# Third attention's preparation: key products inside the normalisation's block, biases added by PE, sums brought out by ACT

## The chip, the cores and the metric

The kernel runs on one core of one Trainium2 chip. The metric is the device time of the whole kernel in microseconds, the median of several runs. The engines are TensorE (PE, with its weight loads shown apart as PEld), VectorE (DVE), ScalarE (ACT), GpSimd (POOL) and SyncE (SP), which issues most transfers. Each engine works through its own list of instructions in order, and they wait for each other by semaphores.

## The reference, cut to what matters

The network has four layers, each of a cross-attention and a feed-forward part, on 16 x 64 = 1024 tokens of 256 values. The change touches the attention of the third layer (its number is 2). Its input is the layer-normalised stream x, and a context `cond` that stays the same throughout:

```python
q  = (x @ Wq + bq).reshape(1, B * N, H, hd)          # H = 16 heads of hd = 16
kv = (cond @ Wkv + bkv).reshape(1, -1, 2, H, hd)
k, v = (kv[:, :, 0], kv[:, :, 1])
q = transpose(q * 1/sqrt(hd));  k = transpose(k);  v = transpose(v)
q = _fq_sym(q, axis=-1)      # s = max|x| / 127; round(x / s) * s, for every token and head
k = _fq_sym(k, axis=-1)
v = _fq_sym(v, axis=2)       # over all tokens
attn = softmax(q @ k^T);  attn = _fq_unsigned(attn);  out = attn @ v
return out @ Wp + bp
```

Every token attends to all 1024 tokens. Queries and keys are rounded to 8 bits with a step of their own for each token and head, values with a step for each of the 256 columns.

## The kernel before, in words

The kernel is a chain of blocks; every block gives each engine its part of the work and ends in a barrier of all engines. Ahead of the third attention stands the feed-forward part of layer 2 (`ffn1`, handed over as `before`), whose first lines also issue the attention's weights and biases (`Loads`, line 1834).

The layer normalisation (`layernorm`, lines 201 to 272) is a block of its own. DVE takes the statistics of the 8 token tiles (lines 220, 223, 226) in two halves, POOL the reciprocal root (244) and the shift (255, 258). ACT normalises the first four tiles (264), DVE the other four (229). PE transposes all eight (line 175, in `pe_transpose_tokens`) into PSUM banks 0 to 3, and ACT stores the transposes into `xT` (line 183) behind its normalising. SP only waits for the loads.

The preparation of the attention is the next block, in `attn2` from line 2639. On PE, for each of 8 token tiles, the query product (`xT` by `wq`) and the key product (`ctxT` by `wkv`) go into one PSUM bank (line 2645), then the value products, transposed, in four parts (2652). A float32 product of two row blocks of weights is four instructions. DVE brings queries and keys out of PSUM and adds both biases in one addition a tile (line 2723). Then, on queries and keys together (4096 values in a partition): the queries' scale (2726), the largest value in each token and head (2729), steps (2730), reciprocal (2731), multiplication (2733), rounding (2734). ACT copies the rounded queries three times into `parts` as bf16 (2688). DVE multiplies the keys by their steps (2738) and splits them into three bf16 parts with six casts (2741) and four subtractions (2746). PE turns 8 query tiles, then 8 key blocks, 8 transposes each (2669), alternating between PSUM banks 6 and 7, and ACT stores them to `qT` and `kT` (2694). SP swaps halves of the turned queries by four transfers (2710), after the fourth and the eighth store. DVE treats the values (2751 to 2759), PE turns them (2675), and ACT stores them (2701). POOL only clears the fourth part (2716).

The attention proper follows as a block of its own from line 2789: scores on PE, largest value on DVE (2865), exponential on ACT (2835), transposing transfers on SP (2825), products with the values on PE (2799). The diff changes there only where the query's step is read from. The order of the work in the two blocks around the change is the order in which the lines are written.

Of the kernel before, what the change touches and what calls it, by code (L numbers as in the profile page):

```python
# [24 lines left out]
P = 128  # L25
# [30 lines left out]
class Core:  # L56


    def __init__(self, nc, ctx, dram):
# [14 lines left out]
        self.rstd = self.sb(ctx, "rstd", [P, NT])  # L74
        self.again = self.sb(ctx, "again", [P, NT])
# [35 lines left out]
def start_loads(c):  # L111
# [4 lines left out]
    with nc.Block() as block:  # L116
# [10 lines left out]
        @block.vector  # L127
        def _(dve):
            nc.vector.memset(c.mhalf[:], -0.5).then_inc(consts, 1)

# [70 lines left out]
def layernorm(c, src, dst, dstT, eps=1e-5, clear=None, transfers=None, zeros=None, twice=False):  # L201
# [3 lines left out]
    with ExitStack() as st:  # L205
# [4 lines left out]
        with nc.Block() as block:  # L210
# [49 lines left out]
            @block.scalar  # L260
            def _(act):
                act.wait_ge(shift_ready, 1)
                for t in halves[0]:
                    nc.scalar.activation(dst[:, t, :], src[:, t, :], ACT.Identity, scale=c.rstd[:, t:t + 1],  # L264
                                         bias=c.shift[:, t:t + 1]).then_inc(norm_ready, 1)
                if dstT is not None:
                    act_store_transposed(c, act, dstT, transposed, stored)

            if dstT is not None:
                @block.tensor  # L270
                def _(pe):
                    pe_transpose_tokens(c, pe, dst, (norm_ready, late_ready), transposed)
# [2318 lines left out]
def attn2(c, before):  # L2591
# [13 lines left out]
    with ExitStack() as st:  # L2605
# [11 lines left out]
        loads = Loads(c, w)  # L2617
        before(c, loads)
        layernorm(c, c.resid, c.norm, c.xT, transfers=loads.wait)
# [4 lines left out]
        sq = c.sb(st, "sq", [P, NT, 2, H])  # L2624
        less = c.sb(st, "less", [P, NT, H])
        sv = c.sb(st, "sv", [P, 2, KC])
        with ExitStack() as inner:
            qk = c.sb(inner, "qk", [P, NT, 2, HID])
# [3 lines left out]
            inv = c.sb(inner, "inv", [P, NT, 2, H])  # L2632
            vT = c.sb(inner, "vT", [P, KC, TOK])
            vb = c.sb(inner, "vb", [P, KC, TOK], BF16)
            (chain_s, pool_s, qk_ready, qk_read, v_ready, vT_ready, vb_ready, parts_ready, turned, stored, v_turned,
             v_stored, query_parts, zeros_set) = (c.sem(inner, n) for n in (
                 "chain", "pool_chain", "qk_ready", "qk_read", "v_ready", "vT_ready", "vb_ready", "parts_ready",
                 "turned", "stored", "v_turned", "v_stored", "query_parts", "zeros_set"))
            with nc.Block() as block:
                @block.tensor  # L2640
                def _(pe):
                    for t in range(NT):
                        for s, (src, w_) in enumerate(((c.xT, wq[:, :, :]), (c.ctxT, wkv[:, :, 0:HID]))):
                            for k in range(KC):
                                last = nc.tensor.matmul(c.psum[:, t, s * HID:(s + 1) * HID],
                                                        src[:, k, t * P:(t + 1) * P], w_[:, k, :], start=k == 0,
                                                        stop=k == KC - 1)
                        last.then_inc(qk_ready, 1)
                    for n, (m, half) in enumerate((m, f) for m in range(KC) for f in range(2)):
                        pe.wait_ge(qk_read, n + 1)  # L2650
                        for k in range(KC):
                            last = nc.tensor.matmul(c.psum[:, n, :], wkv[:, k, HID + m * P:HID + (m + 1) * P],
# [3 lines left out]
                    for n in range(2 * NT):  # L2656
                        s, t = 1 - n // NT, n % NT
                        if t == 0:
                            pe.wait_ge(parts_ready, 1 if s else 2)
                            pe.wait_ge(query_parts, 3)  # L2660
                            pe.wait_ge(zeros_set, 2)
                        b = 6 + n % 2
                        if n >= 2:
                            pe.wait_ge(stored, n - 1)
                        dst = c.psum[:, b, :].bitcast(BF16)
                        for g in range(8):
                            block = (parts[:, 1, t, 2 * g:2 * g + 2, :, :].rearrange("p h f d -> p (h f d)") if s else
                                     key_parts[:, t // 2, 8 * (t % 2) + g].rearrange("p a f d -> p (a f d)"))
                            last = nc.tensor.transpose(dst[:, g * P:(g + 1) * P], block, c.identb[:])
                        last.then_inc(turned, 1)  # L2670
# [10 lines left out]
                def _(act):  # L2681
                    for m in range(KC):
                        act.wait_ge(v_ready, 2 * m + 2)
                        nc.scalar.activation(vT[:, m, :], c.psum[:, 2 * m:2 * m + 2, :].rearrange("p b n -> p (b n)"),
                                             ACT.Identity, bias=bv[:, m:m + 1]).then_inc(vT_ready, 1)
                    act.wait_ge(parts_ready, 1)
                    for f in range(3):
                        nc.scalar.activation(parts[:, 1, :, :, f, :],
                                             qk[:, :, 0, :].rearrange("p t (h d) -> p t h d", d=D),
                                             ACT.Copy).then_inc(query_parts, 1)  # L2690
                    for n in range(2 * NT):
                        s, t = 1 - n // NT, n % NT
                        act.wait_ge(turned, n + 1)
                        nc.scalar.activation(qT[:, 0, :, t * P:(t + 1) * P] if s else
                                             kT[:, 8 * (t % 2):8 * (t % 2) + 8, t // 2 * P:(t // 2 + 1) * P],
# [325 lines left out]
```

## Time and profile before

| | |
|---|---|
| time, three runs | 1777.42 us median (1773.03 to 1777.54) |
| time of the profiled execution | 1769.8 us |
| its span, from the first to the last instruction | 1768.0 us |
| PE busy, share of the span | 1434.3 us, 81% |
| DVE busy | 1050.7 us, 59% |
| ACT busy | 714.4 us, 40% |
| POOL busy | 526.3 us, 30% |
| mean clock granted to PE | 0.855 of full |
| normalisation before the third attention | 738.3 to 747.1 us |
| preparation of the third attention | 747.3 to 801.2 us |

The shares of the whole span are means over some twenty stages with different bounds. For this change only the two last rows of the table matter, 9 and 54 us of the span.

### The profile page before, as it was taken

What the parts mean: (1) busy time and instruction counts of PE and PEld (TensorE: products, weight loads), DVE (VectorE), ACT (ScalarE), POOL (GpSimd) and SP (SyncE); (2) the same over time, 40 slices, a digit from 0 to 9 for tenths busy, and PEclk for the clock granted to TensorE, in tenths of its full rate; (3) what the DMA queues carried; (4) which work ended last, traced back from release to release, by engine and by line L of the source; (5) the groups of instructions that cost most, each with busy time, mean ns of one, the idle gap of its engine ahead of it and who ended that gap; (6) DMA issues with size and microseconds to landing.
All of it is one profiled execution on the core that took longest, in us unless ns stands there. A gap on an engine that the chain in (4) does not pass through costs nothing. (4 is left out here: it accounts for less than half of the span.)

```text
span 1768.0 us, 24081 instructions
## 1 busy us (share of the span) xinstructions
PE 1434.3 (81%) x8078; PEld 990.7 (56%) x8078; DVE 1050.7 (59%) x2523; ACT 714.4 (40%) x1393; POOL 526.3 (30%) x760
## 2 busy tenths in 40 slices
PE   5999985599999759766777549848889999986697
PEld 3666654255555545442333337426678778874596
DVE  4676753522222253587888462668999898874223
ACT  3454541111111321149888312047667676641110
POOL 1121210000000010101111131558888898843111
PEclk8899996699999879885555559969999999987899
DMA  5000000322322001018999725401100010005482
GB/s 203 1 0 0 0 0 23 86 84 83 99 88 63 0 21 61 9 33 155 179 189 181 184 92 171 143 24 49 60 25 25 25 37 1 1 1 202 168 318 89
DMA packets 182094, 140.33 MB, mean 79 GB/s; under 512 B 143117, under 2 KB 161389, under 8 KB 179693
## 3 DMA queue, kind: packets, MB, share of 16 engines
q1 hardware_dynamic: 175980, 105.13, 24.1%
q0 software_dynamic: 5728, 33.95, 5.5%
q8 instruction: 54, 0.88, 0.2%
q14 instruction: 44, 0.35, 0.1%
q10 hardware_dynamic: 288, 0.00, 0.0%
HBM read 94.09 MB, written 9.31 MB: 58 GB/s over the span
## 5 line engine op out<-in xcount | busy, mean ns | idle before, releaser
L2283 POOL TENSOR_SCALAR qs<-qs,neg_mean,rstdh 128x128 f32<-128x128 f32 x384 | 217.6, 580 | 3.4
L869 PE MATMUL psum<-xT,wgu 128*128 128x512 f32 x384 | 175.1, 600 | 2.2 <-PEq L817 2.2
L2865 DVE TENSOR_REDUCE m<-psum 128x1 f32<-128x1024 f32 x128 | 151.8, 1220 | 29.0 <-PE psum L2789 26.9
L2835 ACT ACTIVATE pi<-psum,nb,sq 128x1024 uint16<-128x1024 f32 x128 | 153.0, 1200 | 21.5 <-POOL nb L2853 20.5
L244 POOL TENSOR_TENSOR rstd<-ve,mhalf 128x4 f32<-128x4 f32 x16 | 16.4, 1024 | 484.9 <-DVE ve L226 484.9
L902 DVE TENSOR_TENSOR hT<-psum,silu 128x512 f32<-128x512 f32 x48 | 33.2, 691 | 184.0 <-ACT silu L892 184.0
L892 ACT ACTIVATE silu<-psum 128x512 f32<-128x512 f32 x48 | 28.7, 597 | 217.7 <-PE psum L869 217.7
L869 PEld LDWEIGHTS psum<-xT,wgu 128*128 128x128 f32 x384 | 73.9, 193 | 76.0 <-issue 73.6
L2789 PE MATMUL psum<-kT,qT 64*128 64x512 bf16 x256 | 76.3, 595 | 26.3 <-ACT pi L2835 23.3
L1803 POOL TENSOR_TENSOR rstdh<-veh,mhalf 128x4 f32<-128x4 f32 x40 | 40.3, 1007 | 187.3 <-DVE veh L1712 187.3
L175 PE MATMUL psum<-ident,norm 128*128 128x128 f32 x144 | 34.4, 429 | 74.2 <-ACT norm L264 65.1
L2853 POOL TENSOR_SCALAR nb<-m,less 128x1 f32<-128x1 f32 x128 | 33.8, 264 | 200.9 <-DVE m L2865 200.9
L2279 POOL TENSOR_TENSOR rstdh<-veh,mhalf 128x12 f32<-128x12 f32 x32 | 74.2, 2317 | 57.3 <-DVE veh L2346 57.3
L880 PE MATMUL psum<-wd,hT 128*128 128x256 f32 x384 | 90.9, 379 | 0.4 <-DVE hT L907 0.4
L880 PEld LDWEIGHTS psum<-wd,hT 128*128 128x128 f32 x384 | 72.9, 190 | 30.7 <-issue 22.5
L2332 DVE BATCH_NORM_STATS2 st<-qs 128x6 f32<-128x128 f32 x384 | 80.1, 275 | 13.6 <-ACT qs L2169 13.6
L2799 PEld LDWEIGHTS psum<-v,pT 128*128 128x128 bf16 x1024 | 37.2, 105 | 89.0 <-DMA pT<-pi 70.3
L2086 PE MATMUL psum<-wq,xq 128*128 128x512 f32 x256 | 71.4, 422 | 9.6 <-DVE xq L2308 9.3
L2137 PE MATMUL psum<-wp,attnT 128*128 128x256 f32 x512 | 73.3, 297 | 3.6 <-DVE attnT L2308 3.6
L2799 PE MATMUL psum<-v,pT 128*128 128x16 bf16 x1024 | 48.7, 177 | 32.0 <-DMA pT<-pi 30.5
L2169 ACT ACTIVATE qs<-psum 128x512 f32<-128x512 f32 x96 | 56.7, 600 | 41.9 <-PE psum L2086 26.8
L2137 PEld LDWEIGHTS psum<-wp,attnT 128*128 128x128 f32 x512 | 66.7, 196 | 11.5 <-issue 9.7
(375 smaller groups left out, 3215.1 us busy)
## 6 DMA issues: line engine op xcount, KB each, us to landing
experts<-in_L_w SPq DMA_DIRECT2D x16, 608.0 KB, 6.3
wgu<-in_L_gu SPq DMA_DIRECT2D x30, 256.0 KB, 2.6
by_row<-L_comb SPq DMA_DIRECT2D x16, 384.0 KB, 4.2
by_row<-L_comb SPq DMA_DIRECT2D x16, 256.0 KB, 4.1
raw<-in_L_wproj SPq DMA_DIRECT2D x8, 512.0 KB, 3.5
L_outs<-xg SPq DMA_DIRECT2D x31, 128.0 KB, 2.8
wd<-in_L_dn SPq DMA_DIRECT2D x24, 128.0 KB, 2.5
L_wq<-in_L_wq SPq DMA_DIRECT2D x1, 2048.0 KB, 7.8
```

The lines of the kernel that those rows point to most:

```text
L869: last = nc.tensor.matmul(c.psum[:, 2 * half + side, :], wgu[:, u, k, side * P:(side + 1) * P], c.xT[:, k, half * HALF:(half + 1) * HALF], ...
L880: last = nc.tensor.matmul(c.psum[:, 4 + 2 * half + q // 2, q % 2 * HID:(q % 2 + 1) * HID], hT[:, half, q * P:(q + 1) * P], wd[:, u, :], st ...
L2086: last = nc.tensor.matmul(ps[:, bank, :], xq[:, XQ[s], k, tile], w_[:, low, k, :], start=k == 0 and low == 0, stop=k == KC - 1 and low == 1)
L2137: last = nc.tensor.matmul(ps[:, bank, 0:HID], attnT[:, h, :], weights.wp[:, x % 2, low, h, :], start=h == 0 and low == 0, stop=h == 7 and ...
L2169: nc.scalar.activation(dst, ps[:, place["P", n, j] % 2, :], ACT.Copy).then_inc(evacuated, 1)
L2279: chain.after(g.tensor_tensor(rstd[:, n % 2, :], ve[:, n % 2, :], mhalf[:], ALU.pow))
L2283: last = g.tensor_scalar(part, part, neg_mean[:, n % 2, col:col + 1], rstd[:, n % 2, col:col + 1], ALU.add, ALU.mult)
L2332: chain.add(g.bn_stats(st6[:, 4 * ((1, 2, 0)[j]) + h, :], qs[:, slot(n, (1, 2, 0)[j]), h * HD:(h + 1) * HD]))
L2789: last = nc.tensor.matmul(c.psum[:, 2 * ((i * H + h) % 3) + f, :], qT[rows, int(h % 2 != f), h // 2, i * P:(i + 1) * P], kT[rows, h, :], s ...
L2799: last = nc.tensor.matmul(c.psum[:, 6, h * D:(h + 1) * D], pT[:, h % RING2, k * P:(k + 1) * P], v[:, k, h * D:(h + 1) * D], start=k == 0, ...
L2835: nc.scalar.activation(pi[:, h % RING2, :], c.psum[:, 2 * ((i * H + h) % 3):2 * ((i * H + h) % 3) + 2, :].rearrange("p b n -> p (b n)"), A ...
L2865: g.tensor_reduce(m[:, h:h + 1], c.psum[:, 2 * ((i * H + h) % 3):2 * ((i * H + h) % 3) + 2, :], XY, ALU.max).then_inc(max_ready, 1)
```

## The change

The key products are given their own function. Those of the first four tiles are computed by PE at the start of the normalisation's block, into PSUM banks 4 and 5; ACT brings them out before it normalises. The other four key tiles are computed first in the preparation's block, then the queries, then the values. The biases of keys and queries are no longer added by DVE: PE adds each with one more product, of a row of ones (`ones`, one partition) by the bias row, into the same sum. ACT, not DVE, copies the sums from PSUM, two tiles at a time. DVE works on keys alone and then on queries alone; the queries' scale goes into the steps. Two of the three bf16 copies of the queries come from DVE's rounding, one from ACT. The keys are split in two halves. PE turns four query tiles, eight key blocks and four query tiles, in separate pairs of banks.

```diff
@@ start_loads: DVE
             nc.vector.memset(c.mhalf[:], -0.5).then_inc(consts, 1)
+            nc.vector.memset(c.ones[:], 1.0).then_inc(consts, 1)
@@ layernorm
             @block.scalar
             def _(act):
+                if act_first is not None:
+                    act_first(act)
                 act.wait_ge(shift_ready, 1)
...
                 @block.tensor
                 def _(pe):
+                    if pe_first is not None:
+                        pe_first(pe)
                     pe_transpose_tokens(c, pe, dst, (norm_ready, late_ready), transposed)
@@ attn2
+        def key_products(pe, tiles):
+            for t in tiles:
+                at = c.psum[:, 4 + t // 2, t % 2 * HID:(t % 2 + 1) * HID]
+                for k in range(KC):
+                    nc.tensor.matmul(at, c.ctxT[:, k, t * P:(t + 1) * P], wkv[:, k, 0:HID], start=k == 0, stop=False)
+                last = nc.tensor.matmul(at, c.ones[:], bias[0:1, 1, :], start=False, stop=True)
+                if t % 2:
+                    last.then_inc(k_ready, 1)
+
+        def keep_keys(act, b):
+            act.wait_ge(k_ready, b + 1)
+            nc.scalar.activation(kraw[:, 2 * b:2 * b + 2, :], c.psum[:, 4 + b, :].rearrange("p (t n) -> p t n", t=2),
+                                 ACT.Copy).then_inc(k_read, 1)
+
+        def pe_first(pe):
+            loads.wait(pe)
+            key_products(pe, range(0, NT // 2))
+
+        def act_first(act):
+            for b in range(2):
+                keep_keys(act, b)
+
         before(c, loads)
-        layernorm(c, c.resid, c.norm, c.xT, transfers=loads.wait)
+        layernorm(c, c.resid, c.norm, c.xT, transfers=loads.wait, pe_first=pe_first, act_first=act_first)
@@ attn2, preparation: PE
+                    key_products(pe, range(NT // 2, NT))
                     for t in range(NT):
-                        for s, (src, w_) in enumerate(((c.xT, wq[:, :, :]), (c.ctxT, wkv[:, :, 0:HID]))):
-                            for k in range(KC):
-                                last = nc.tensor.matmul(c.psum[:, t, s * HID:(s + 1) * HID], ...
-                        last.then_inc(qk_ready, 1)
+                        at = c.psum[:, t // 2, t % 2 * HID:(t % 2 + 1) * HID]
+                        for k in range(KC):
+                            nc.tensor.matmul(at, c.xT[:, k, t * P:(t + 1) * P], wq[:, k, :], start=k == 0, stop=False)
+                        last = nc.tensor.matmul(at, c.ones[:], bias[0:1, 0, :], start=False, stop=True)
+                        if t % 2:
+                            last.then_inc(q_ready, 1)
...
+                    for t in range(4):
+                        turn_queries(t)     # waits for query_parts 3; banks 0, 1
+                    for n in range(NT):
+                        turn_keys(n)        # waits for keys_split 1, 2; banks 2, 3
+                    for t in range(4, NT):
+                        turn_queries(t)
@@ ACT
+                    for b in range(2, 4):
+                        keep_keys(act, b)
+                    for b in range(4):
+                        act.wait_ge(q_ready, b + 1)
+                        nc.scalar.activation(qraw[:, 2 * b:2 * b + 2, :], ..., ACT.Copy).then_inc(q_read, 1)
                     for m in range(KC):
                         act.wait_ge(v_ready, 2 * m + 2)
...
-                    act.wait_ge(parts_ready, 1)
-                    for f in range(3):
-                        nc.scalar.activation(parts[:, 1, :, :, f, :], ..., ACT.Copy).then_inc(query_parts, 1)
+                    act.wait_ge(query_parts, 1)
+                    nc.scalar.activation(parts[:, 1, :, :, 2, :], parts[:, 1, :, :, 0, :], ACT.Copy).then_inc(query_parts, 1)
...
@@ SP
-                        sp.wait_ge(stored, 4 * half + 4)
+                        sp.wait_ge(q_stored, 4 * half + 4)
@@ DVE
-                    for t in range(NT):
-                        dve.wait_ge(qk_ready, t + 1)
-                        g.tensor_tensor(qk[:, t], ..., bias[:], ALU.add).then_inc(qk_read, 1)
-                    chain.after(g.tensor_scalar(qk[:, :, 0, :], qk[:, :, 0, :], D ** -0.5, None, ALU.mult))
...
+                    for half in range(2):
+                        part = slice(4 * half, 4 * half + 4)
+                        dve.wait_ge(k_read, 2 * half + 2)
+                        chain.add(g.tensor_reduce(sk[:, part], keys[:, part], X, ALU.max, apply_absolute_value=True))
+                    chain.join()
+                    # steps, reciprocal, multiplication, rounding, multiplication by the steps: keys alone
+                    dve.wait_ge(q_read, 4)
+                    chain.after(g.tensor_reduce(sq[:], queries, X, ALU.max, apply_absolute_value=True))
+                    chain.after(g.tensor_scalar(steps, steps, D ** -0.5 * (1 / 127.0), 1e-8, ALU.mult, ALU.max))
+                    chain.after(g.reciprocal(inverse, steps))
+                    chain.add(g.tensor_scalar(less[:], sq[:], -1.0, None, ALU.mult))
+                    chain.after(g.tensor_scalar(inverse, inverse, D ** -0.5, None, ALU.mult))
+                    chain.after(g.tensor_tensor(flat, flat, bc(inverse, [P, NT * H, D]), ALU.mult))
+                    for f in range(2):
+                        g.tensor_scalar(parts[:, 1, :, :, f, :], queries, ROUND, ROUND, ALU.add, ALU.subtract
+                                        ).then_inc(query_parts, 1)
+                    for s in range(2):      # the halves of the keys
+                        # six casts and four subtractions of half the size as before
+                        dve.sem_inc(keys_split, 1)
@@ attention proper: ACT
-                                         ACT.Exp, scale=sq[:, i, 0, h:h + 1], bias=nb[:, h:h + 1],
+                                         ACT.Exp, scale=sq[:, i, h:h + 1], bias=nb[:, h:h + 1],
```

## Rows read from the trace of the kernel before

**Rows 1.** Stages: PE, PEld, DVE, ACT, POOL busy us (instructions), granted clock, DMA share, GB/s.
```profile
747.30:762.00 14.70, 14.64 (x66) 12.66 (x67) 5.39 (x8) 0.00 (x0) 3.55 (x2) 1.00 0.00 1
```

**Rows 2.** Timeline, loads and normalisation: start us, us, engine, line, operation, count, idle before.
```profile
659.90 0.43 SPq L1834 DMA_DIRECT2D L_wkv<-in_L_wkv  x1
...
738.30 1.41 DVE L220 BATCH_NORM_STATS2 stats<-resid 128x6 f32<-128x256 f32 x4 [0.32 <-PEq L402]
...
742.04 2.08 ACT L264 ACTIVATE norm<-resid,shift,rstd 128x256 f32<-128x256 f32 x4 [13.21 <-POOL shift L258]
...
742.70 3.72 PE L175 MATMUL psum<-ident,norm 128*128 128x128 f32 x16 [11.03 <-ACT norm L264]
...
745.75 1.30 ACT L183 ACTIVATE xT<-psum 128x512 f32<-128x512 f32 x2 [0.26 <-PE psum L175]
...
747.36 1.10 PE L2645 MATMUL psum<-L_wq,xT 128*128 128x256 f32 x4 [0.94 <-PEq L210]
```

**Rows 3.** Timeline, the preparation's products and DVE's work behind them.
```profile
761.25 7.03 PE L2652 MATMUL psum<-ctxT,L_wkv 128*128 128x512 f32 x16
...
762.17 1.23 DVE L2726 TENSOR_SCALAR qk<-qk 128x2048 f32<-128x2048 f32 x1
...
763.43 4.42 DVE L2729 TENSOR_REDUCE sq<-qk 128x256 f32<-128x4096 f32 x1
...
768.22 1.75 DVE L2731 RECIPROCAL inv<-sq 128x256 f32<-128x256 f32 x1
...
776.98 5.51 ACT L2688 ACTIVATE parts<-qk 128x2048 bf16<-128x2048 f32 x3 [7.55 <-DVEq L2735]
777.04 2.29 DVE L2738 TENSOR_TENSOR qk<-qk,sq 128x2048 f32<-128x2048 f32 x1
779.36 1.29 DVE L2741 CAST parts<-qk 128x1024 bf16<-128x1024 f32 x2
780.69 2.36 DVE L2746 TENSOR_TENSOR qk<-qk,parts 128x1024 f32<-128x1024 f32 x2
```

**Rows 4.** Timeline, turning and storing, to the preparation's end.
```profile
782.59 1.86 PE L2669 MATMUL psum<-identb,parts 128*128 128x128 bf16 x16 [14.32 <-issue]
...
783.64 1.94 ACT L2694 ACTIVATE qT<-psum 128x1024 bf16<-128x1024 bf16 x2 [1.15 <-PE psum L2669]
...
788.26 1.22 DVE L2751 TENSOR_REDUCE sv<-vT 128x1 f32<-128x1024 f32 x1 [0.15 <-DVE parts L2741]
...
791.91 7.45 ACT L2694 ACTIVATE kT<-psum 128x1024 bf16<-128x1024 bf16 x8
...
793.85 0.68 DVE L2759 TENSOR_SCALAR vb<-vT 128x1024 bf16<-128x1024 f32 x1
...
799.16 2.03 ACT L2701 ACTIVATE v<-psum 128x1024 bf16<-128x1024 bf16 x2
```

**Rows 5.** First attention, products of 128 and of 64 rows; last, L1604 alone: min/median/max.
```profile
168.99 0.50 PE L1569 MATMUL psum<-kT,qT 128*128 128x64 f32 x3
169.42 1.14 PE L1604 MATMUL psum<-probsT,v 64*128 64x256 f32 x8
170.49 1.13 PE L1547 MATMUL psum<-L_wk,src 128*128 128x512 f32 x2
...
L1604 PE MATMUL psum<-probsT,v x16: 376/376/481, 169.4 to 177.3; 64*128 64x256 f32 x16
```

**Rows 6.** Short windows, columns as in Rows 1; the clock is the number before the last two.
```profile
735.00:736.00 1.00, 0.00 (x0) 0.00 (x0) 0.96 (x2) 0.00 (x0) 0.00 (x0) 0.95 0.00 0
...
746.00:747.00 1.00, 0.42 (x3) 0.17 (x1) 0.00 (x0) 0.89 (x2) 0.00 (x0) 0.93 0.00 0
...
594.00:595.00 1.00, 0.13 (x1) 0.16 (x1) 0.05 (x1) 0.56 (x1) 0.00 (x0) 0.50 0.00 0
599.00:600.00 1.00, 1.00 (x3) 0.43 (x2) 0.00 (x0) 0.75 (x1) 0.00 (x0) 0.82 0.00 0
...
788.00:790.00 2.00, 1.80 (x17) 1.39 (x16) 1.74 (x5) 1.88 (x2) 0.00 (x0) 0.50 0.42 92
```

More of the change, by code:

```diff
@@ L74, in __init__ @@
         self.rstd = self.sb(ctx, "rstd", [P, NT])
+        self.ones = self.sb(ctx, "ones", [1, P])
         self.again = self.sb(ctx, "again", [P, NT])
@@ L198, in _, with layernorm @@
                 act_store_transposed(c, act, dst, transposed, stored)
-def layernorm(c, src, dst, dstT, eps=1e-5, clear=None, transfers=None, zeros=None, twice=False):
+def layernorm(c, src, dst, dstT, eps=1e-5, clear=None, transfers=None, zeros=None, twice=False, pe_first=None, act_first=None):
     nc, halves = c.nc, (range(0, NT // 2), range(NT // 2, NT))
@@ L2685, in _ @@
                                              ACT.Identity, bias=bv[:, m:m + 1]).then_inc(vT_ready, 1)
-                    act.wait_ge(parts_ready, 1)
-                    for f in range(3):
[L2688 to L2695, printed above, removed]
-                                             c.psum[:, 6 + n % 2, :].bitcast(BF16).rearrange("p (g n) -> p g n", g=8),
-                                             ACT.Copy).then_inc(stored, 1)
+                    act.wait_ge(query_parts, 1)
@@ new lines, in _, with store_queries @@
+                    nc.scalar.activation(parts[:, 1, :, :, 2, :], parts[:, 1, :, :, 0, :], ACT.Copy).then_inc(query_parts, 1)
+                    def store_queries(t):
+                        act.wait_ge(q_turned, t + 1)
+                        nc.scalar.activation(qT[:, 0, :, t * P:(t + 1) * P], c.psum[:, t % 2, :].bitcast(BF16).rearrange(
+                            "p (g n) -> p g n", g=8), ACT.Copy).then_inc(q_stored, 1)
+                    for t in range(4):
+                        store_queries(t)
@@ L2698, in _ @@
+                    for n in range(NT):
+                        act.wait_ge(k_turned, n + 1)
+                        nc.scalar.activation(kT[:, 8 * (n % 2):8 * (n % 2) + 8, n // 2 * P:(n // 2 + 1) * P],
+                                             c.psum[:, 2 + n % 2, :].bitcast(BF16).rearrange("p (g n) -> p g n", g=8),
+                                             ACT.Copy).then_inc(k_stored, 1)
+                    for t in range(4, NT):
+                        store_queries(t)
                     pb = c.psum[:, 4:6, :].bitcast(BF16)
@@ L2728, in _ @@
-                    steps, inverse = sq[:].rearrange("p t s h -> p (t s h)"), inv[:].rearrange("p t s h -> p (t s h)")
-                    chain.after(g.tensor_reduce(steps, flat, X, ALU.max, apply_absolute_value=True))
+                    keys = kraw[:].rearrange("p t (h d) -> p t h d", d=D)
+                    queries = qraw[:].rearrange("p t (h d) -> p t h d", d=D)
+                    steps, inverse = sk[:].rearrange("p t h -> p (t h)"), inv[:, 0]
+                    for half in range(2):
+                        part = slice(4 * half, 4 * half + 4)
+                        dve.wait_ge(k_read, 2 * half + 2)
+                        chain.add(g.tensor_reduce(sk[:, part], keys[:, part], X, ALU.max, apply_absolute_value=True))
@@ L2737, in _ @@
-                    keys = qk[:, :, 1, :].rearrange("p t (h d) -> p t h d", d=D)
-                    chain.after(g.tensor_tensor(keys, keys, bc(sq[:, :, 1, :], [P, NT, H, D]), ALU.mult))
-                    for f in range(3):
-                        for a in range(2):
-                            chain.add(g.tensor_copy(key_parts[:, :, :, a, f, :], keys[:, 4 * a:4 * a + 4]))
-                        chain.join()
-                        if f < 2:
+                    flat = kraw[:].rearrange("p t (h d) -> p (t h) d", d=D)
@@ L2747, in _ @@
                             chain.join()
-                    dve.sem_inc(parts_ready, 1)
+                            if f < 2:
+                                for a in range(2):
+                                    at = keys[:, 4 * a + 2 * s:4 * a + 2 * s + 2]
+                                    chain.add(g.tensor_tensor(at, at, key_parts[:, 2 * s:2 * s + 2, :, a, f, :],
+                                                              ALU.subtract))
+                                chain.join()
```

77 lines of the change are left out of this document (41 added, 36 removed).

## Prediction, made before the changed kernel was run

> **What bounds the kernel now.** I read the table of stages first, to find which engine carries the preparation of the third attention (747.3 to 801.2 us). From 747.3 to 762.0 PE is busy 14.64 of 14.70 us at full clock, 2.4 GHz [rows 1]: the key and query products are its bound, and DVE only follows. Then I read the timeline. The block before, the normalisation, runs 738.3 to 747.1: statistics on DVE, normalising on ACT from 742.04, transposes on PE from 742.70, stores on ACT up to 747.06 [rows 2]; PE has nothing to do for 11.03 us before its first transpose. After the products DVE alone carries the path: scale, largest value, reciprocal, scaling, rounding [rows 3]; ACT waits until 776.98 to copy the queries, and PE until 782.59 to turn them. From 783.64 on ACT is the bound: sixteen stores without a pause worth naming, then two of values, end at 801.19 [rows 4]. So there are three bounds in a row, PE, DVE, ACT, and the preparation takes 801.2 - 747.3 = 53.9 us. All of it is on the path, since every block ends in a barrier.
>
> **The bias product, the edit on which the sum turns.** 64 product instructions take from 747.36 to 761.25, 0.217 us each [rows 2, 3]; a token tile of keys or of queries is 4 of them, 0.87 us. After the change every tile gets one more product, of one row (ones) by 256 columns: 2 more instructions. The trace has no product of one row. Its own price lies between 0 and the 0.43 us of one with all rows; I take 0.43, since the products with 64 rows take 0.376 us each for the same 256 columns, as full ones do [rows 5], and keep 0. The Trainium skill (TensorE: Matmul & The Clock Gate, Step-by-step) says that the row count doesn't matter to the timing of a weight load; by it the price would be the 0.43 as well.
>
> Then there is the change between products of all rows and of few. In the first attention PE goes from full products to products of 64 rows and back. The last score product began at 169.22 (three in 0.50 us at a pitch of 0.11, each 0.275 long); the next began at 169.42 and its first took 0.481 us in place of 0.376 [rows 5]: 0.09 + 0.105 = 0.20 us lost. On the way back, the 64-row stream ends at about 170.39, the next product starts at 170.49, and the two take 1.13 us where two of 512 columns take 2 x 0.427 + 0.17 = 1.02: 0.20 us lost again. If a product of one row is set up like one of 64, a tile pays 2 x 0.20 = 0.40 us. Bounds: 0 (the one row is treated as a full product) and 0.5 (the weight load for one row hides nothing at all). I take 0.40, the nearest row. So a tile costs 0.87 + 0.43 + 0.40 = 1.70 us, twice what it did.
>
> The rule behind it, which speaks against this change: the Trainium skill (TensorEngine Tiling (Array Packing), Tiling Modes, Key Properties) says that changing the tiling mode drains TensorE. By that rule the tile costs 1.70 us and the forecast below holds; if one row were no mode of its own it would cost 1.30, which is the first rival. The trace agrees with the rule for 64 rows (0.20 us each way); it has no case with one row.
>
> **The normalisation's block.** The weights and biases were issued at 659.9 and the lines behind it [rows 2], 78 us earlier, so the new wait on them costs nothing. PE starts key products when the block starts, about 738.3. But its clock had fallen to half (1.2 GHz) at 735.95, 4.3 us after its last product [rows 6]. It came back 3.4 us after the first transposes here (742.70 to 746.1), and elsewhere 4.5 us after dense products had begun (0.13 us of PE in the window to 595, and 0.82 granted from 599 to 600) [rows 2, 6]. I take 4.5. At half rate a tile is 6 x 0.43 + 2 x 0.27 = 3.1 us (0.27 is an estimate: the drain doubled, the rest as before). In 4.5 us 1.45 tiles are done, the other 2.55 take 4.3 us: the last ends near 747.2. Behind that wait stand, on ACT, the two stores of keys and then the normalising of the first half; on PE, the transposes. ACT's last store of keys ends 0.16 + 0.65 us later, at 748.0, and the normalising starts 6.0 us later than at 742.04. The tail behind it (742.04 to 747.06) runs with transposes at full rate, which gives back 0.5. DVE's half of the normalising had 2 us to spare and waits for nobody. **Block: +5.5 us.** Bounds: +3.4 if PE has full clock at once, +9.6 if it stays at half for all four tiles.
>
> **The preparation's block, from its own start.** PE: 12 tiles x 1.70 = 20.4 us, all sums in PSUM at 20.7. (Before, the two kinds of product ended at 14.1.) ACT's last store of queries, 0.6 us as a store of the transposes takes, ends at 21.3. The keys are done on DVE well before: their last store is at 7.7, then largest value 1.1, reciprocal 0.9, two multiplications of 2.3, rounding 1.2, small ones: 15.8. That work and the eight additions of biases are hidden or gone; what hides the keys is PE's query products, and without these (bias product for nothing) DVE would set 15.8 itself.
> DVE then treats the queries alone, 2048 elements where it had 4096: largest value 4.42 / 2 = 2.2, steps 0.25, reciprocal 1.75 / 2 = 0.9, two small ones 0.45, multiplication 2.3, the first rounding into bf16 1.3 (a cast of 1024 took 0.65), with gaps 7.6: 28.9 [rows 3]. ACT's one copy takes 1.85 (5.51 / 3): 30.8, and PE turns the first query there. Before, that was at 782.59 - 747.3 = 35.3. The value products end at 27.7 on PE and their stores at 28.9: just in time, ahead of ACT's copy.
> Then DVE rounds once more (30.2) and splits keys in two halves. Each has the six casts and four subtractions at half size, (3.9 + 4.7) / 2 plus the fixed part of ten more instructions, 4.8: 35.0 and 39.8. ACT stores four queries from 31.4 to 35.3 (8 in 8.27 us before), four key blocks to 39.4 and stands still until the second half is turned, 40.4; then 4 x 0.93 for keys [rows 4], 4 x 0.97 for queries, 2 x 1.02 for values: 50.1. The values' rounding ends 6.3 us after the last cast (788.26 to 794.53), at 46.1, and PE has them turned before ACT gets there, so it is off the path. SP's second pair of swaps now leaves at 48.1, after the first waits of its queue; the scores need them only for the fifth tile, and the pT transfers behind them start 3.4 us into the next block. Cost 0, bound +1.
> **Block: 50.1 - 53.9 = -3.8 us.** Without the drain (12 x 0.40) it would be -8.6.
>
> The memset of `ones` lies beside the first transfers, cost 0. The scale of the exponent is the same column in another tile, cost 0.
>
> **Sum.** 5.5 - 3.8 = +1.7 us. The profiled execution has a span of 1768.0 and a time of 1769.8, so its changed kernel would take 1771.5; the median of the runs shown, 1777.42, is 0.4% above it, and on that scale the forecast is **1779.1 us**.
>
> **Rivals.** *No drain for one row.* The tile costs 1.30 us. Block one is +3.8, block two -8.6: -4.8, **1772.6 us**. For it: nothing in the trace has one row. If the bias product itself is also cheap (0), the queries are ready when DVE has finished the keys, and a further microsecond goes. Against it: the 64-row products pay in both directions.
> *The clock doesn't return while the bias products run.* In the turning of the queries PE worked from 782.59 with short gaps and still had 1.2 GHz at 790 [rows 4, 6]: 7 us of work with gaps didn't bring it back. The same would happen from 738.3 if drains and one-row products count like those gaps. Place: the normalisation's block. Price: four tiles at 3.1 us, +9.6 there, -3.8 later: +5.8, **1783.2 us**. It decides from the point at which the clock returns later than 9 us after the first key product. If the preparation also begins at half, its 12 tiles cost 1.4 us more each, +17: 1800 us. Against it: here transposes that had waited for ACT brought the clock back in 3.4 us.
> *The clock falls again between key products and preparation.* PE idles about 2.5 us in pieces before the block ends. A fall there costs the first tiles of the block up to 2.5 us: within the forecast's own range.
>
> **Chances.** Forecast 0.55, own range 1775 to 1783; no drain 0.18; clock stays at half 0.27 (of it 0.07 for the large loss). 0.3% of this kernel is 5.3 us, about what a measurement can tell from nothing. Faster needs less than 1772.1: half of the second case, with some weight for terms of the forecast that I made too large (bias product, splitting): 0.17. Slower needs more than 1782.7: most of the third case and the tail of the first: 0.28. Same: 0.55. The range reaches from 1771 (no drain) to 1788 (clock late) and leaves out the large loss.
>
> **What would show it.** Drain: in the key and query products the start of one tile to the next is 1.70 us at full clock, not 1.30. Clock: the one-microsecond windows from 738 on turn from 0.50 to 1.00 near 743. Block one: the first normalising on ACT near 748.0 where it was 742.04. Order of the path: DVE idle for about 5 us ahead of the largest value of the queries, released by ACT's store, then ACT idle about 1 us before the fifth key store. Block two about 50 us long. The prediction is wrong if tiles take 1.30 us, if the normalising starts before 746 or after 751, or if the preparation's end is set by the values.

## The result

The changed kernel takes 1779.42 us (median of 20 runs, 1775.88 to 1787.63), the kernel before 1775.84 in the same sessions (20 runs, 1769.79 to 1780.22). The medians differ by 3.6 us. The ratio that is worked out over all of these runs is 1.0026, with a 95% interval of 1.0016 to 1.0037, which is 4.6 us slower, 2.8 to 6.6. This is clear of zero, and small: under 0.4% even at the upper end. The spans of the profiled executions are 1768.0 and 1775.8 us.

Most of that span's difference stands in the two blocks that the change touches. From the first statistics of the normalisation to the first clear of the preparation, and from there to the load of the exponential's table with which the attention begins, the timelines give:

| block | before | changed | difference |
|---|---|---|---|
| normalisation | 738.30 to 747.32: 9.02 us | 739.29 to 757.89: 18.60 us | +9.58 |
| preparation | 747.32 to 801.46: 54.14 us | 757.89 to 808.23: 50.34 us | -3.80 |
| both | 63.16 us | 68.94 us | +5.78 |

Another 0.99 us stands before these blocks and 1.0 behind, where the code is the same; stages elsewhere differ by as much from one execution to another. Two more executions of the changed kernel gave 18.60 and 50.32, 18.60 and 50.33 us: the blocks repeat to 0.02 us.

The timeline of the changed kernel in the normalisation's block (start us, us, engine, line, operation, count, idle before), which answers to [rows 2]:

```profile
739.29 2.05 PE L2634 MATMUL psum<-L_wkv,ctxT 128*128 128x256 f32 x4 [6.64 <-PEq L408]
...
742.41 2.08 PE L2634 MATMUL psum<-L_wkv,ctxT 128*128 128x256 f32 x4
...
744.42 1.22 PE L2635 MATMUL psum<-bias,ones 1*128 1x256 f32 x2
745.57 1.35 PEld L2634 LDWEIGHTS psum<-L_wkv,ctxT 128*128 128x128 f32 x4 [0.65 <-issue]
745.57 2.08 PE L2634 MATMUL psum<-L_wkv,ctxT 128*128 128x256 f32 x4
...
751.98 0.60 ACT L2641 ACTIVATE kraw<-psum 128x512 f32<-128x512 f32 x1 [5.71 <-PE psum L2635]
752.48 2.07 ACT L268 ACTIVATE norm<-resid,shift,rstd 128x256 f32<-128x256 f32 x4
753.12 3.87 PE L177 MATMUL psum<-ident,norm 128*128 128x128 f32 x16 [1.17 <-ACT norm L268]
```

A key tile, from 742.41 to 745.57, takes 3.16 us. The normalising on ACT starts 13.19 us after the block's first instruction, where it was 3.74 [rows 2], and ACT waits for PE just before. The windows show why the tiles are so long (busy us and counts of PE, PEld, DVE, ACT, POOL, then granted clock, DMA share, GB/s):

```profile
742.00:746.00 4.00, 4.00 (x9) 2.11 (x8) 2.55 (x11) 0.33 (x1) 1.86 (x4) 0.50 0.00 0
746.00:750.00 4.00, 4.00 (x9) 2.34 (x9) 0.00 (x0) 0.27 (x1) 0.00 (x0) 0.50 0.00 0
750.00:754.00 4.00, 2.83 (x8) 1.15 (x7) 0.00 (x0) 2.02 (x5) 0.00 (x0) 0.50 0.00 0
754.00:757.00 3.00, 2.99 (x14) 2.29 (x12) 0.00 (x0) 2.22 (x5) 0.00 (x0) 0.50 0.00 0
757.00:758.00 1.00, 0.07 (x1) 0.10 (x1) 0.06 (x1) 0.60 (x1) 0.11 (x1) 0.82 0.00 0
758.00:778.00 20.00, 20.00 (x72) 11.53 (x72) 9.37 (x7) 2.99 (x5) 3.44 (x2) 1.00 0.00 0
```

PE had half clock for all four key tiles and for the transposes behind them. Full clock came back between 757 and 758, as the block ended. The preparation's products then ran at full clock:

```profile
757.93 1.10 PE L2634 MATMUL psum<-L_wkv,ctxT 128*128 128x256 f32 x4 [0.94 <-PEq L212]
...
759.59 1.13 PE L2634 MATMUL psum<-L_wkv,ctxT 128*128 128x256 f32 x4
760.65 0.29 PEld L2635 LDWEIGHTS psum<-bias,ones 1*128 1x128 f32 x2 [0.33 <-issue]
760.65 0.69 PE L2635 MATMUL psum<-bias,ones 1*128 1x256 f32 x2
761.27 0.73 PEld L2634 LDWEIGHTS psum<-L_wkv,ctxT 128*128 128x128 f32 x4 [0.33 <-issue]
761.27 1.13 PE L2634 MATMUL psum<-L_wkv,ctxT 128*128 128x256 f32 x4
...
778.86 2.29 DVE L2798 TENSOR_REDUCE sq<-qraw 128x128 f32<-128x2048 f32 x1 [5.10 <-ACT qraw L2734]
...
788.38 1.89 PE L2698 MATMUL psum<-identb,parts 128*128 128x128 bf16 x16 [3.12 <-ACT parts L2741]
789.45 1.94 ACT L2745 ACTIVATE qT<-psum 128x1024 bf16<-128x1024 bf16 x2 [1.12 <-PE psum L2698]
...
798.37 1.94 ACT L2752 ACTIVATE kT<-psum 128x1024 bf16<-128x1024 bf16 x2 [1.16 <-PE psum L2709]
```

From 759.59 to 761.27 a tile takes 1.68 us. Four product instructions of all rows stream in 0.87 us at the pitch of [rows 2, 3], two of one row in 0.43; the other 0.38 are lost at the two changes, half on each side: the four full products take 1.06 us up to the next start (759.59 to 760.65), the two of one row 0.62 (760.65 to 761.27). DVE waits 5.10 us for the queries. The first query is turned 30.5 us into the block, where it was 35.3 [rows 4], and ACT waits 1.16 us for the second half of the keys.

### The profile page after: what moved, and what is told of

The parts are those of the page before. It is cut to its first block and busy times, and to the rows that moved or that the text cites. A ratio compares the mean times of both kernels' runs of the same rounds, so it can differ in the third digit from the quotient of the medians.

```text
span 1775.8 us, 24160 instructions
## 1 busy us (share of the span) xinstructions
PE 1451.8 (82%) x8110; PEld 994.4 (56%) x8110; DVE 1049.7 (59%) x2533; ACT 715.7 (40%) x1399; POOL 524.5 (30%) x760
## 5 line engine op out<-in xcount | busy, mean ns | idle before, releaser
L2143 PEld LDWEIGHTS psum<-wp,attnT 128*128 128x128 f32 x512 | 67.4, 197 | 12.6 <-issue 10.8
```

What stands on the lines that cost most here:

```text
L2143: last = nc.tensor.matmul(ps[:, bank, 0:HID], attnT[:, h, :], weights.wp[:, x % 2, low, h, :], start=h == 0 and low == 0, stop=h == 7 and ...
```

## The experiments

All are edits of the changed kernel, and ratios are to the kernel before. Theory A: the price is the change between products of one row and of all rows, twice a tile, and PE comes into its tiles at half clock and doesn't leave it while such tiles run. Theories B and C are named where they stand. "Blocks" are the two lengths as above, normalisation and preparation.

**e1, bias products with all rows.** The bias stands in every partition, so that the identity times it gives the same sums.

```diff
-nc.tensor.matmul(at, c.ones[:],  bias[0:1, 1, :], start=False, stop=True)   # and for the queries
+nc.tensor.matmul(at, c.ident[:], bias[:, 1, :],   start=False, stop=True)
```

> The bias products use all 128 rows (identity by the bias, which stands in every partition) instead of one row; all else as in the changed kernel. Theory A (each product of one row between products of all rows costs two changes of about 0.2 us, and these gaps also kept the clock at half in the normalisation's block): a tile takes 1.30 us in the preparation instead of 1.69, the preparation's block 45.4 us instead of 50.1, and the clock returns 3 to 7 us after the first key product, so that the normalisation's block takes about 13 us instead of 18.3. In all 9 to 10 us less than the changed kernel, some 5 less than before. Theory B (what costs is that there are more instructions on PE, and their rows don't matter): tiles stay at 1.69 us and both blocks as they are. Theory C (drains as in A, but the clock stays at half in the normalisation's block for another reason): preparation 45.4, normalisation's block about 16.

Ratio 0.9957 (0.9941 to 0.9972), blocks 12.53 and 45.84 us. The timeline of e1 in the normalisation's block, PE's products and ACT's first wait:

```profile
739.37 2.05 PE L2634 MATMUL psum<-L_wkv,ctxT 128*128 128x256 f32 x4 [6.65 <-PEq L408]
...
744.18 1.03 PE L2634 MATMUL psum<-L_wkv,ctxT 128*128 128x256 f32 x4
...
745.47 1.03 PE L2634 MATMUL psum<-L_wkv,ctxT 128*128 128x256 f32 x4
...
746.97 0.60 ACT L2641 ACTIVATE kraw<-psum 128x512 f32<-128x512 f32 x1 [1.99 <-PE psum L2635]
```

and its windows over the same stretch:

```profile
740.00:743.00 3.00, 3.00 (x9) 2.37 (x8) 2.90 (x16) 0.00 (x0) 1.36 (x3) 0.50 0.03 8
743.00:744.00 1.00, 1.00 (x5) 0.82 (x4) 0.29 (x3) 0.00 (x0) 0.67 (x2) 0.64 0.00 0
744.00:747.00 3.00, 2.93 (x14) 2.25 (x12) 1.39 (x4) 0.63 (x2) 0.44 (x1) 1.00 0.00 0
```

As many instructions, as many columns, but a tile is 1.29 us (744.18 to 745.47) at full clock, and the clock was back 4.3 us after the first product. Both halves of theory A hold; B (the number of instructions) and C (the clock stays for another reason) fall. A tile with a bias product of one row costs 0.39 us more than one with all rows (1.68 against 1.29). That this is the changes and not a slow product of one row is what e7 shows.

**e2, no bias products.** The biases of queries and keys are left out of the sums.

```diff
-last = nc.tensor.matmul(at, c.ones[:], bias[0:1, 1, :], start=False, stop=True)   # and for the queries
```

> The changed kernel without the bias products: the biases of the third attention's queries and keys are left out of the sums. Theory A: a tile takes 0.87 us, the clock returns within the key products of the normalisation's block, this block takes about 11 us, and the preparation is bound by the keys' work on DVE, 44 to 45 us: about 13 us less than the changed kernel. Theory B gives the same here. Theory C (clock stays at half there anyway): the normalisation's block takes 12.5 us. If the order of the work in itself were at fault, the kernel would still not be faster than before.

Ratio 0.9938 (0.9922 to 0.9954), blocks 10.84 and 42.48 us. The order of the work in itself, the moved key tiles included, is worth 9.8 us in the two blocks. The normalisation's block is 1.8 us longer than before even so: ACT still normalises behind its stores of keys. The preparation came out 2 us shorter than expected, because I had taken the keys' work on DVE to end at 15.8 us; without the wait for the last keys it ends at 12.7.

**e3, keys not moved.** All eight key tiles in the preparation.

```diff
-layernorm(c, c.resid, c.norm, c.xT, transfers=loads.wait, pe_first=pe_first, act_first=act_first)
+layernorm(c, c.resid, c.norm, c.xT, transfers=loads.wait)
...
-key_products(pe, range(NT // 2, NT))
+loads.wait(pe)
+key_products(pe, range(NT))
...
-for b in range(2, 4):      # ACT
+for b in range(4):
     keep_keys(act, b)
```

> All eight key tiles are computed in the preparation's block, with the one-row bias products; nothing is put before the normalisation. Theory A (the move costs more than it saves, since the four tiles run at half rate and ACT holds the normalising back behind them): the normalisation's block is back at 8.8 us, the preparation grows by 4 x 1.69 to 56.8: about 2.8 us less than the changed kernel, 2.9 more than before. Rival (the key products are hidden in the normalisation's block and only the bias products cost): as slow as the changed kernel or up to 6.7 us slower.

Ratio 1.0019 (1.0002 to 1.0036), blocks 9.00 and 57.48 us: 66.48, 2.5 less than in the changed kernel and 3.3 more than before. The move costs 9.60 us in one block and saves 7.14 in the other (four tiles of 1.69 are 6.74). The ratios of the two kernels overlap; it is the blocks that tell them apart.

**e4, biases by DVE.** No bias products and no copies on ACT; four key tiles stay ahead of the transposes on PE.

```diff
-last = nc.tensor.matmul(at, c.ones[:], bias[0:1, 1, :], start=False, stop=True)   # and for the queries
-layernorm(..., pe_first=pe_first, act_first=act_first)
+layernorm(..., pe_first=pe_first)
@@ DVE, for two tiles of keys at a time; the queries alike
+dve.wait_ge(k_ready, b + 1)
+g.tensor_tensor(kraw[:, 2 * b:2 * b + 2, :], c.psum[:, 4 + b, :].rearrange("p (t n) -> p t n", t=2),
+                bias[:, 1:2, :].to_broadcast([P, 2, HID]), ALU.add).then_inc(k_read, 1)
```

> No bias products, and ACT brings nothing out: DVE adds the biases while it brings the sums out of PSUM, two tiles in one addition. The four key tiles stay at the head of PE's work in the normalisation's block, but ACT's normalising no longer stands behind them. Theory A: the normalisation's block takes 9 to 10 us (PE is free for the transposes at 5.7 us), the preparation about 44.6 (the queries' work starts 5.4 us earlier than in the changed kernel): 14 us less than the changed kernel and 8 to 9 less than before. Theory C: the block takes 11 us. If DVE's eight additions cost what the copies on ACT saved, 50 us for the preparation.

Ratio 0.995 (0.9933 to 0.9968), blocks 8.68 and 44.34 us. The timeline of PE in e4:

```profile
740.51 5.87 PE L2634 MATMUL psum<-L_wkv,ctxT 128*128 128x256 f32 x16 [6.64 <-PEq L408]
746.22 1.91 PE L177 MATMUL psum<-ident,norm 128*128 128x128 f32 x16
749.23 3.69 PE L2634 MATMUL psum<-L_wkv,ctxT 128*128 128x256 f32 x16 [1.10 <-PEq L212]
752.75 7.07 PE L2677 MATMUL psum<-L_wq,xT 128*128 128x256 f32 x32
```

Four key tiles cost 5.7 us of PE, and the transposes behind them take 1.91 us in place of 3.72 [rows 2]. The clock is up by then (granted 0.54 from 744 to 745, 1.00 from 745 on), and ACT's four tiles are nearly normalised when PE gets to them; in e1, at full clock but in step with ACT's normalising, the same transposes take 2.78 us, and in e6, without waits but at half clock, 3.67. The block is 0.3 us shorter than before, and the key products in it are free. This is what the change could have been; it is faster than both kernels.

**e5, clock kept.** Five products, whose result nobody reads, on PE in the block before.

```diff
@@ add_gated, for the second layer's feed-forward part
+@block.tensor
+def _(pe):
+    for _ in range(5):
+        nc.tensor.matmul(c.psum[:, 0, :], c.ident[:], c.ctxT[:, 0, 0:HALF], start=True, stop=True)
```

> The changed kernel with five products of 512 columns (their result is not used) on PE in the block before the normalisation, where PE had nothing to do; they end before DVE does. They keep PE's clock at full until the key products begin. Theory A (the key products in the normalisation's block are dear because they run at half rate; with one-row products between them the clock doesn't come back): tiles take 1.69 us there too, the normalising on ACT starts 7.6 us after the block's start instead of 13.2, the block takes 12.5 to 13 us instead of 18.6, the preparation stays at 50.3: 6 us less than the changed kernel, level with before. Rival (the block is long for another reason, or the clock falls during these products whatever came before): 18.6 us.

Ratio 0.9995 (0.998 to 1.001), blocks 12.51 and 50.75 us. The timeline of PE in e5:

```profile
736.95 4.53 PE L413 MATMUL psum<-ctxT,ident 128*128 128x512 f32 x10 [1.65 <-PEq L316]
741.94 1.10 PE L2640 MATMUL psum<-L_wkv,ctxT 128*128 128x256 f32 x4 [0.47 <-PEq L408]
...
743.60 1.13 PE L2640 MATMUL psum<-L_wkv,ctxT 128*128 128x256 f32 x4
...
745.28 1.13 PE L2640 MATMUL psum<-L_wkv,ctxT 128*128 128x256 f32 x4
```

The tiles, changes and all, take 1.68 us here, and the block is 6.09 us shorter. So the clock alone was worth 6.1 us of the loss, and the rival that the clock falls during these products whatever came before is out. But it did fall behind them. The windows of e5, from the end of the key products (748.72) to the end of the transposes:

```profile
749.00:750.00 1.00, 0.10 (x1) 0.10 (x2) 0.00 (x0) 1.00 (x3) 0.00 (x0) 0.89 0.00 0
750.00:753.00 3.00, 3.00 (x14) 2.39 (x15) 0.00 (x0) 2.45 (x6) 0.00 (x0) 0.50 0.00 0
753.00:754.00 1.00, 0.55 (x4) 0.31 (x2) 0.00 (x0) 0.96 (x2) 0.00 (x0) 0.90 0.00 0
```

From 749.8 to 753.2 PE had half clock again, so that the transposes took 3.65 us here too. The fall came 1.1 us after the last of these products; in the kernel before, ahead of the same block, it came 4.3 us after the last product.

**e6, ACT's stores of keys behind its normalising.**

```diff
-if act_first is not None:
-    act_first(act)
 act.wait_ge(shift_ready, 1)
 for t in halves[0]:
     nc.scalar.activation(dst[:, t, :], ..., ACT.Identity, ...).then_inc(norm_ready, 1)
+if act_first is not None:
+    act_first(act)
```

> The changed kernel with ACT's two stores of keys behind its four normalisings. Theory A (PE, not ACT's order, holds the block: it is busy with key products until 12.6 us after its start): the normalising is back at 3.7 us, but the transposes start only at 12.7, then run without gaps; the block takes 17 us instead of 18.6, in all 1.5 us less than the changed kernel. Rival (ACT's order alone is at fault): the block goes back to about 10 us, 8 us less.

Ratio 1.0114 (1.0092 to 1.0137), blocks 17.16 and 67.80 us. The normalisation's block behaved as theory A said. The preparation took 17.5 us more, which I had not expected here. It is no chance of one execution: all six took 1791.25 us or more, and the slowest of the changed kernel's twenty took 1787.63. The windows of e6:

```profile
738.00:750.50 12.50, 12.50 (x25) 6.58 (x25) 5.10 (x22) 2.67 (x5) 2.47 (x4) 0.50 0.01 2
750.50:755.00 4.50, 3.66 (x17) 3.26 (x16) 0.00 (x0) 2.98 (x5) 0.00 (x0) 0.50 0.00 0
755.00:793.00 38.00, 37.90 (x73) 20.18 (x73) 9.43 (x7) 2.98 (x5) 3.55 (x2) 0.50 0.00 0
793.00:797.00 4.00, 4.00 (x5) 1.76 (x6) 3.28 (x3) 0.60 (x1) 0.00 (x0) 0.51 0.00 0
797.00:800.00 3.00, 3.00 (x8) 1.33 (x7) 2.90 (x5) 1.11 (x1) 0.00 (x0) 1.00 0.00 0
```

For 38 us PE shows as busy 37.90 us at half clock, through the last four key tiles and all query tiles. Full clock came only at 797, 4 us into the value products (from 792.91), which are dense. The same instructions ran at full clock throughout in the changed kernel's preparation, where they had begun at full clock. Why the transposes ahead of them brought the clock back in the changed kernel and not here (750.49 to 754.16, without a wait) stays open.

**e7, one bias product for two tiles**, of 512 columns and one row, ahead of the products. The bias row stands twice in its tile for that.

```diff
+if t % 2 == 0:
+    nc.tensor.matmul(c.psum[:, 4 + t // 2, :], c.ones[:], bias[0:1, 1].rearrange("p r n -> p (r n)"),
+                     start=True, stop=False)
 for k in range(KC):
-    nc.tensor.matmul(at, ..., start=k == 0, stop=False)
-last = nc.tensor.matmul(at, c.ones[:], bias[0:1, 1, :], start=False, stop=True)
+    last = nc.tensor.matmul(at, ..., start=False, stop=k == KC - 1 and t % 2 == 1)
```

> One bias product of one row and 512 columns for two tiles, ahead of their products, in place of two of 256 columns: the same columns, half as many changes between one row and all rows. Theory A (the changes cost): 1.48 us a tile in the preparation instead of 1.69, its block 2.4 us shorter (47.9); in the normalisation's block about 1.3 us less if the clock stays at half, and 4 more if it comes back. Theory B (a one-row product streams slowly, the changes cost nothing): 1.69 us a tile, nothing changes.

Ratio 1.0029 (1.0014 to 1.0045), blocks 16.84 and 53.86 us. Two query tiles at full clock in e7, and two key tiles at half:

```profile
757.82 2.04 PE L2635 MATMUL psum<-bias,ones 1*128 1x512 f32 x2 [0.94 <-PEq L212]
759.79 3.78 PE L2637 MATMUL psum<-L_wkv,ctxT 128*128 128x256 f32 x8
763.51 2.07 PE L2635 MATMUL psum<-bias,ones 1*128 1x512 f32 x2
...
772.20 1.12 PE L2680 MATMUL psum<-bias,ones 1*128 1x512 f32 x2
773.25 1.99 PE L2682 MATMUL psum<-L_wq,xT 128*128 128x256 f32 x8
775.17 1.12 PE L2680 MATMUL psum<-bias,ones 1*128 1x512 f32 x2
```

At full clock two tiles take 2.97 us (772.20 to 775.17), 1.48 each, where they took 3.37: half the changes, half their price, with as many columns of one row as before. The instructions of one row are halved in number too, but the loss is not theirs alone: it stands in equal parts on both sides, 0.2 us in the 1.05 from 772.20 to 773.25 and 0.2 in the 1.92 from there to 775.17. So the price lies at the changes, and a product of one row streams as fast as one of all rows, 0.43 us for 256 columns. At half clock two tiles take 5.69 us (757.82 to 763.51) against 6.31, and the normalisation's block is 1.8 us shorter. The gain in the preparation did not come. The windows show the clock:

```profile
752.00:753.00 1.00, 0.32 (x1) 0.00 (x0) 0.00 (x0) 0.64 (x2) 0.00 (x0) 0.94 0.00 0
...
755.00:756.00 1.00, 1.00 (x7) 1.00 (x8) 0.00 (x0) 0.95 (x2) 0.00 (x0) 0.76 0.00 0
756.00:769.00 13.00, 12.06 (x25) 6.52 (x23) 1.22 (x1) 1.84 (x4) 3.55 (x2) 0.50 0.00 0
769.00:770.00 1.00, 1.00 (x3) 0.29 (x2) 0.04 (x1) 0.60 (x1) 0.00 (x0) 0.91 0.00 0
```

It came back at 752.1, when the key products of the first block were about to end, and fell at 755.5, during the transposes. So the preparation began at half clock: its four key tiles took 11.4 us where two times 2.97 would be 5.9. The clock rose at 769.1, as these tiles ended, and all query tiles ran at full clock. This is a smaller case of e6.

**e8, as e4, with all eight key tiles in the preparation.**

```diff
-layernorm(..., pe_first=pe_first)
+layernorm(...)
...
-key_products(pe, range(NT // 2, NT))
+loads.wait(pe)
+key_products(pe, range(NT))
```

> As e4_dve_bias (biases by DVE out of PSUM), but all eight key tiles in the preparation. Theory A (the move is worth something once the key products are dense): the normalisation's block stays at 9.0, the preparation takes 3 us more than in e4_dve_bias (47.3 instead of 44.3), so that this is 6 to 7 us less than before. Rival (the gain of e4_dve_bias is the order of DVE's work alone, PE's early tiles give nothing): 44 to 45 us, as fast as e4_dve_bias.

Ratio 0.9946 (0.9925 to 0.9967), blocks 9.01 and 48.12 us: 57.13, against 53.02 in e4. In the trace the move saves 4.1 us once the key products are dense. The times don't tell e4 and e8 apart (0.995 and 0.9946, each uncertain by 0.2%); whether the 4 us reach the end of the kernel stays open.

**The changed kernel twice more**, for its trace:

> The changed kernel once more, for its trace alone. If the clock of PE comes back at another point from one execution to the next, the normalisation's block takes 12 to 19 us and the preparation 50 to 68 us here (in e6_key_stores_behind it took 67.8 with the same products); if it always comes back with the transposes, 18.6 and 50.3 again.

> As r1_changed_again, one more execution: 18.6 and 50.3 us for the two blocks if the clock comes back with the transposes each time, up to 68 for the preparation if it does not.

Both times 18.60 us, then 50.32 and 50.33. The clock returned with the transposes each time, at 758.0 and 757.8, half a microsecond before the preparation. What came out in e6 did not come out here in three traces. The times of these two single executions were 1779.80 and 1779.86 us, and a single one of the kernel before beside them took 1767.09.

Put together (us):

| | biases | key tiles moved | normalisation | preparation | both |
|---|---|---|---|---|---|
| before | DVE | no | 9.02 | 54.14 | 63.16 |
| e8 | DVE | no | 9.01 | 48.12 | 57.13 |
| e4 | DVE | four | 8.68 | 44.34 | 53.02 |
| e3 | PE, one row | no | 9.00 | 57.48 | 66.48 |
| changed | PE, one row | four | 18.60 | 50.34 | 68.94 |
| e1 | PE, all rows | four | 12.53 | 45.84 | 58.37 |

The order of the work gains 6.0 us (before to e8), the move 4.1 more (e8 to e4), and the bias products of one row with their copies on ACT cost 15.9 (e4 to changed), of which 10.6 are the changes of rows and the clock (e1 to changed). In the times e1 is 7.6 us faster than the kernel before (5.0 to 10.5), where its two blocks give 4.8; what makes up the rest is not shown.

## Why the prediction was right or wrong

The time came out where it was forecast, 1779.42 us for 1779.1, and that is luck. The sum had one term wrong, and in the blocks it was the second rival that came true. The sum was set on 1777.42 us, the median of three runs, where twenty gave 1775.84: this 1.6 us too much made up for most of the 1.9 us by which the sum fell short of the medians' difference of 3.6. By its own signs the prediction was wrong in its mechanism: the normalising was not to start after 751, and it started at 752.48, which is 751.5 when both kernels are counted from the start of this block.

- *The tile.* Forecast 1.70 us at full clock and 3.1 at half; measured 1.68 and 3.16. The row of the 64-row products of the first attention [rows 5] gave the price of the one-row product's changes to within 0.01 us a change. e1 and e7 show that it is the changes. By the Trainium skill (TensorEngine Tiling (Array Packing), Tiling Modes, Key Properties) a change of mode drains TensorE; this case agrees, for one row as for 64, with 0.2 us each way. That a product of one row is a mode of its own is inferred from this price; no record names the mode.
- *The normalisation's block.* Forecast +5.5, measured +9.58: the step that failed is "I take 4.5", the time after which the clock comes back. It didn't come back for 12.6 us of key products. The bound that I had written for it, +9.6, is what happened, and e5 shows the term by itself: with the clock up for the key products, the same block is 12.51 us, +3.5, where the bound for full clock at once was +3.4. For dense products, or a bias product of all rows, 4.5 us was about right (4.3 in e1, 4.4 in e2 and e4); I applied it to products with changes of rows between them, though [rows 4, 6] showed seven us of work with gaps at half clock.
- *The order on ACT.* The prediction had the normalising wait behind the stores of keys, and it did, at 752.48. e6 shows that moving the stores alone brings the normalising back to 3.74 us and the block down by only 1.4: PE holds it.
- *The preparation's block.* Forecast -3.8, measured -3.80. Its steps: queries' largest value at 21.3 us, measured 20.97; first store of a turned query at 31.4, measured 31.56; DVE idle about 5 us before the queries, measured 5.10; ACT idle about 1 us before the fifth key store, measured 1.16; length 50.1, measured 50.34. (The forecast took the preparation before as 53.9 us, to ACT's last store; the table has 54.14, to the attention's first instruction. By the forecast's end the changed kernel's block is 50.07 us.) Without the changes it was to be -8.6; e1 measured -8.3.
- *The keys hidden behind the query products.* Right in the changed kernel. The value given for the uncovered case, 15.8 us for the end of the keys, was for key tiles with bias products; in e2 it was 12.7.
- *The sum.* Forecast +1.7, in the two blocks +5.78, in the times +4.6 (2.8 to 6.6). The times' interval leaves out +1.7 and holds +5.8, which the second rival had said for this case. Its larger form, the preparation at half clock for 17 us more, did not come in the changed kernel, but in e6 it did, at +17.5.
- *The first rival*, no drain, is out by e1 and e7.
- *The third rival*, a fall of the clock between the key products and the preparation, had no place in the changed kernel, where the clock was down until 757.4. With the clock up it came (e5, 749.8 to 753.2), and it was over before the preparation began at 754.45.

## What to carry to other kernels

A product of one row into a sum of full products costs its columns and two changes between one row and all rows, 0.39 us here, about as much again as the product itself (0.43); when the operand stands in all partitions anyway, a product of all rows with the identity adds the same bias without them. Work that is put into PE's idle time may begin at the clock to which PE has fallen (half here, granted 0.50): price it at that rate, look for a row in which work with the same gaps brought the clock back, not the nearest dense one, and ask who stands behind it in the queues.

## What the runs showed of the hardware that was not expected

While tiles with a one-row product each ran, PE's clock stayed at whichever level it had when they began. Full products with one-row products between them ran 38 us at half clock without a rise (e6, 755 to 793), and 20 us at full clock without a fall (the changed kernel, 758 to 778), the same instructions in the same order; PE shows as busy for 37.90 and 20.00 us of these. With half as many changes it did rise, but only after 11 us (e7, 740.94 to 752.1 and 757.82 to 769.1). And it fell 1.1 us after the last of such tiles (e5), where in the kernel before it fell 4.3 us after the last product ahead of the same block. The rise and the early fall rest on one trace each. The Trainium skill (TensorE: Matmul & The Clock Gate, What's actually happening) has the clock rise when TensorE is kept at work; for dense products that agrees (e1, where it was back 4.3 us after the first product), for these it does not, and the measurement decides. And a change of rows at half clock costs about 0.3 us, not twice the 0.2: of 3.16 us a tile, 2.55 are streaming (three times the 0.85 us that two products of all rows take in e1 at half clock, 741.21 to 742.06) and 0.6 the two changes.
